# Middle phase of a three-phase layer kernel: 128-column score weights and a new engine order

### Which function is being tuned?

```
normed = ln(hidden) * g1 + b1
scores = sigmoid(normed @ Wr + br)
k = round(0.15 * 64) = 10            # the 10 nodes of a graph with the lowest scores
idx = top_k(-scores, k)
q, kk, v = normed @ Wq + bq, normed @ Wk + bk, normed @ Wv + bv      # 12 heads of 32
attn_out = softmax(q kk^T / sqrt(32)) v @ Wo + bo                    # used at picked nodes
pooled = sum(scores / (sum(scores) + 1e-6) * normed)
mix_out = (normed + scores * pooled) @ Wm + bm                       # used at all other nodes
h = hidden + where(picked, attn_out, mix_out)
```

### What does the change do?

The stationary operand of the score product becomes 128 columns wide instead of 120 (the eight columns more are zeros or are not read in the result). `lists` moves on VectorE from the end of a pass to before `kv_low` of product 5. The normalizing calls for the next tokens (`first_norm`, `z_high`, `z_low`) are put together earlier in ScalarE's and VectorE's orders. On TensorE `mix` and `scatter` of tile 3 come ahead of the logits and of key product 0; before they stood between key products 0 and 1.

```diff
-        GSTEP = KC * ROWQ + KC * PICK
+        GSTEP = KC * P + KC * PICK
...
 (ScalarE, body)
                     score_exp(nx)
                     kv_high(nx, 0)
+                if norm:
+                    for t in range(TILES):
+                        first_norm(ah, t)
+                if proj:
                     kv_high(nx, 1)
                 if norm:
                     for t in range(TILES):
-                        first_norm(ah, t)
+                        z_high(ah, t)
                 if proj:
                     kv_high(nx, 2)
                 if main:
                     exp(s)
-                if norm:
-                    z_high(ah, 0)
...
-                if norm:
-                    z_high(ah, 3)
...
 (VectorE, body)
                 if main:
                     q_low(s)
+                if tail:
+                    finish(prev, 2)
                 if norm:
                     stats(ah)
                 if tail:
-                    finish(prev, 2)
+                    finish(prev, 3)
                 if proj:
                     logits(nx)
                     kv_low(nx, 0)
                     sigmoid(nx)
-                if tail:
-                    finish(prev, 3)
-                if proj:
                     kv_low(nx, 1)
-                if main:
-                    score_max(s)
-                if proj:
-                    kv_low(nx, 2)
-                if main:
-                    score_norm(s)
-                if proj:
-                    compare(nx)
                 if norm:
                     z_low(ah, 0)
-                if proj:
-                    kv_low(nx, 3)
-                if norm:
                     z_low(ah, 1)
-                if proj:
-                    kv_low(nx, 4)
-                if main:
-                    pT_low(s)
+                if main:
+                    score_max(s)
                 if norm:
                     z_low(ah, 2)
-                if proj:
+                    z_low(ah, 3)
+                if proj:
+                    kv_low(nx, 2)
+                if main:
+                    score_norm(s)
+                if proj:
+                    kv_low(nx, 3)
+                    compare(nx)
+                    kv_low(nx, 4)
+                if main:
+                    pT_low(s)
+                if proj:
+                    lists(nx)
                     kv_low(nx, 5)
-                if norm:
-                    z_low(ah, 3)
                 if main:
                     ctx_low(s)
                 if proj:
                     kv_low(nx, 6)
                 if main:
                     rows_low(s)
-                if proj:
-                    lists(nx)
...
 (TensorE, scores)
-                        st = lambda t: t[:, GSTEP * g + ROWQ * k:GSTEP * g + ROWQ * k + ROWQ]
-                        last = three(X[0:ROWQ, c], st(qh), st(ql), kh[:, s % 2, k, c], kl[:, s % 2, k, c],
+                        st = lambda t: t[:, GSTEP * g + P * k:GSTEP * g + P * k + P]
+                        last = three(X[:, c], st(qh), st(ql), kh[:, s % 2, k, c], kl[:, s % 2, k, c],
...
 (TensorE, body)
                 if tail:
-                    mix(prev, 2)
-                    scatter(prev, 2)
+                    for t in (2, 3):
+                        mix(prev, t)
+                        scatter(prev, t)
                 if proj:
                     log_of(nx)
                     kv(nx, 0)
-                if tail:
-                    mix(prev, 3)
-                    scatter(prev, 3)
-                if proj:
                     kv(nx, 1)
```

More of the change, by code:

```diff
@@ L1458, in body @@
                     kv_high(nx, 0)
-                    kv_high(nx, 1)
                 if norm:
@@ L1463, in body @@
                 if proj:
+                    kv_high(nx, 1)
+                if norm:
+                    for t in range(TILES):
+                        z_high(ah, t)
+                if proj:
                     kv_high(nx, 2)
@@ L1472, in body @@
                     scatter_out(s)
-                if norm:
-                    z_high(ah, 1)
                 if proj:
@@ L1478, in body @@
                     pT_high(s)
-                if norm:
-                    z_high(ah, 2)
                 if proj:
                     kv_high(nx, 5)
-                if norm:
-                    z_high(ah, 3)
                 if main:
@@ L1670, in body @@
                     sigmoid(nx)
-                if tail:
-                    finish(prev, 3)
-                if proj:
                     kv_low(nx, 1)
+                if norm:
+                    z_low(ah, 0)
+                    z_low(ah, 1)
                 if main:
                     score_max(s)
+                if norm:
+                    z_low(ah, 2)
+                    z_low(ah, 3)
                 if proj:
@@ L1681, in body @@
                 if proj:
+                    kv_low(nx, 3)
                     compare(nx)
-                if norm:
-                    z_low(ah, 0)
-                if proj:
-                    kv_low(nx, 3)
-                if norm:
-                    z_low(ah, 1)
-                if proj:
                     kv_low(nx, 4)
@@ L1692, in body @@
                     pT_low(s)
-                if norm:
-                    z_low(ah, 2)
                 if proj:
+                    lists(nx)
                     kv_low(nx, 5)
-                if norm:
-                    z_low(ah, 3)
                 if main:
```

### What did one profiled run look like?

How to read it: one execution, slowest core, us unless ns; L and a number is a source line. 1 busy time by engine, 2 the same in 40 slices (tenths; PEclk the granted TensorE clock), 3 DMA queues, 4 the chain that set the end, 5 groups by cost and what they waited for, 6 DMA issues and landing times. The chain is left out here.

```text
span 2030.4 us, 51154 instructions
## 1 busy us (share of the span) xinstructions
PE 1843.6 (91%) x22162; PEld 1135.5 (56%) x22162; DVE 1227.7 (60%) x2535; ACT 772.6 (38%) x1242; POOL 409.1 (20%) x473
## 2 busy tenths in 40 slices
PE   5999999999558988988988983999999999999999
PEld 2566666666435666666666652555555555555554
DVE  5777777777575666665666545555555555554554
ACT  3455454554234444444444323223222222222221
POOL 3565665656410100100100000000000000000000
PEclk9999999999769999999999986999999999999999
DMA  3112212121120111111111005011111111111100
GB/s 102 55 44 70 71 46 73 49 66 39 50 102 17 40 56 33 54 42 33 63 33 33 32 17 176 32 47 48 47 47 46 46 46 48 66 65 54 47 16 32
DMA packets 88954, 105.77 MB, mean 52 GB/s; under 512 B 25651, under 2 KB 88246, under 8 KB 88758
## 3 DMA queue, kind: packets, MB, share of 16 engines
q1 hardware_dynamic: 88758, 102.87, 15.8%
HBM read 65.11 MB, written 37.75 MB: 51 GB/s over the span
## 5 line engine op out<-in xcount | busy, mean ns | idle before, releaser
L885 ACT ACTIVATE mlp_act<-mlp_u_ps,mlp_u_bias,mlp_u_scale 128x512 f32<-128x512 f32 x192 | 149.2, 777 | 519.0 <-PE mlp_u_ps L1074 519.0
L963 DVE TENSOR_SCALAR mlp_act_high<-mlp_act,mlp_act_scale 128x512 f16<-128x512 f32 x192 | 93.4, 486 | 357.5 <-ACT mlp_act L885 271.2
L1091 PE MATMUL mlp_y_ps<-mlp_w_high,mlp_act_high 128*128 128x384 f16 x768 | 250.4, 326 | 1.3 <-DVE mlp_w_low L955 1.3
L1093 PE MATMUL mlp_y_ps<-mlp_w_high,mlp_act_low 128*128 128x384 f16 x768 | 250.4, 326 | 0.0
L1092 PE MATMUL mlp_y_ps<-mlp_w_low,mlp_act_high 128*128 128x384 f16 x768 | 250.4, 326 | 0.0
L1073 PE MATMUL mlp_u_ps<-mlp_zT_low,mlp_w_high 128*128 128x512 f16 x576 | 219.3, 381 | 0.0
L1072 PE MATMUL mlp_u_ps<-mlp_zT_high,mlp_w_high 128*128 128x512 f16 x576 | 219.3, 381 | 0.0
L1074 PE MATMUL mlp_u_ps<-mlp_zT_high,mlp_w_low 128*128 128x512 f16 x576 | 219.2, 380 | 0.0
L965 DVE SCALAR_TENSOR_TENSOR mlp_act_low<-mlp_act,mlp_act_scale,mlp_act_high 128x512 f16<-128x512 f32 x192 | 144.3, 751 | 6.8
L840 POOL TENSOR_SCALAR mlp_minus_mean<-mlp_mean_var 128x4 f32<-128x4 f32 x16 | 3.7, 234 | 660.9 <-DVE mlp_mean_var L928 660.9
L278 POOL TENSOR_TENSOR gnn_scores<-gnn_scores,gnn_row_max 128x768 f32<-128x768 f32 x64 | 94.3, 1474 | 167.7 <-DVE gnn_row_max L477 167.7
(11 more groups left out here) (347 smaller groups left out, 5050.7 us busy)
## 6 DMA issues: line engine op xcount, KB each, us to landing
gnn_x_in<-in_x_dram SPq DMA_DIRECT2D x16, 768.0 KB, 4.6
x_dram<-gnn_x_out SPq DMA_DIRECT2D x16, 768.0 KB, 4.5
mix_x_in<-x_dram SPq DMA_DIRECT2D x16, 768.0 KB, 6.0
h_dram<-mix_h_out SPq DMA_DIRECT2D x16, 768.0 KB, 4.3
mlp_h_in<-h_dram SPq DMA_DIRECT2D x16, 768.0 KB, 4.5
mlp_x_in<-x_dram SPq DMA_DIRECT2D x16, 768.0 KB, 7.0
out_dram<-mlp_out SPq DMA_DIRECT2D x16, 768.0 KB, 8.2
mlp_w_staging<-in_L_ffn_W_dram SPq DMA_DIRECT2D x6, 768.0 KB, 8.5
```

Of the source, the lines that this page charges most:

```text
L885: s_.activation(act32[:, c % 2, :], u_ps[c % BANKS][:], ACT.Gelu, bias=ubias[:, c:c + 1], scale=us[:, 0:1]).then_inc(gelu_done, 1)
L1091: mm(y, ah[:, c % RING, tk], w2h[:, c, :], start=c == 0, stop=False)
L1093: last = mm(y, al[:, c % RING, tk], w2h[:, c, :], start=False, stop=c == FC - 1)
```

### What were the times without the change?

| what | value |
|---|---|
| time, median of 3 (lowest to highest) | 2028.18 us (2027.7 to 2028.56) |
| the profiled execution: its own time, its span | 2032.23 us, 2030.4 us |
| busy over the span | PE 91%, DVE 60%, ACT 38%, POOL 20% |
| granted clock in 800 to 920 us (middle phase) | 1.00 in every stretch of 20 us |
| one pass of the middle phase | 37.7 us: `picked` starts at 734.5 and, 8 passes later, at 1036.2 |
| VectorE in one such pass, us each | z low 0.61, k low 0.75, v low 0.55, row max 0.69, subtraction 0.69, row sum 0.68, normalizing 0.69, three comparisons 1.2, p low 0.65, four context lows 1.65 |

### Faster or slower?

Change in run time: -3.0%.

The changed kernel takes 1967.66 us (1965.27 to 1969.08, four runs) against 2028.28 us: a ratio of 0.970, 95% interval 0.9683 to 0.9717, 60.6 us less. The graph attention and the MLP are as they were: in the two traces the first picked matmul starts at 619.8 and 618.7 us, and from the MLP's first matmul to the end it is 787.3 and 787.1 us. The mixer lost the time. An undisturbed pass of it, that is, the usual one among those in which TensorE's granted clock doesn't fall, went from 37.47 to 33.76 us, read from the first picked matmul to the next. (The 37.7 us given ahead are a mean over eight passes, of which one took 38.57 us; by the first picked matmuls, at 734.54 and 1035.38 us, that mean is 37.6 us.)

The account below looks back on a forecast made before the run. TensorE was taken to bound the middle phase: up to 5.8 us a pass removed, 2.5 us given back by VectorE, net 3.3 us, over some 15 passes 49 us. Forecast 1980 us, between 1962 and 1999.

Parts of the forecast that it names:

- The 37.7 us given ahead: Middle phase (mixer): length of a pass before the change, of which TensorE waits 3.9 us in three places.
- the load of 120 columns sets the score product's pitch, and 128 columns make it 29 ns: Score product, 72 matmuls: the 120-column load sets their 55 ns pitch; 29 ns at 128 columns, 1.9 us less a pass.
- all of these 1.9 us lie on TensorE's path: Score product: the whole 1.9 us saved by wider weights was claimed to shorten TensorE's path in each pass.
- almost all of the 2.1 us for the lists goes: Pick lists on VectorE: moved ahead of value product 5's low part, they end TensorE's wait, almost all of 2.1 us.
- VectorE's new order makes TensorE wait 2.5 us a pass elsewhere: VectorE's queue: new TensorE waits of 1.0 us for k low 2, 0.75 for p low, 0.8 for v low 5.
- a pass gained 3.71 us and not 3.3: Middle phase: the predicted net gain was 3.3 us a pass, up to 5.8 us removed less 2.5 us of new waits.
- the gain is 15 passes times one number: Middle phase: the net 3.3 us a pass, over some 15 passes, was to give 49 us.
- late statistics from GpSimd might turn the sign: first_norm ahead of k high 1 waits for GpSimd; k low 1 comes late, new waits reach 6.5 us, about 2039 us; slower 0.03.

### Why was the prediction right, and where its sizes were off?

The main cause of the 60.6 us: TensorE bounds the mixer, and its path lost the wait for the pick lists and half of the score product. With these two edits alone, the lists earlier on VectorE and 128 columns of score weights, the kernel took 1981.4 us against 2031.5 us beside it, 50.1 us less. The new places of mix and scatter on TensorE, with VectorE's finish calls beside them, gave most of the rest (1971.1 us with them). The regrouped z calls and comparisons took another 0.32 us off a pass, a difference that the times don't resolve.

Step by step an undisturbed pass goes so: 37.47 us before; 36.44 with the lists moved; 34.62 with the wide weights too; 34.08 with mix and scatter of tile 3 ahead of the logits and VectorE's finish calls moved (0.37 of the gain is the wait for the copy); 33.76 with the z calls and comparisons regrouped. That is 1.03 + 1.82 + 0.54 + 0.32 = 3.71 us.

- That the load of 120 columns sets the score product's pitch, and 128 columns make it 29 ns: right. The pitch went from 54.7 to 29.2 ns, 1.84 us a pass against 1.9 predicted. The load rows of the two kernels (busy us in all, mean ns), first of before, then of after, show that 128 columns load faster than 120:

```profile
L1823 PEld LDWEIGHTS mix_chain_ps<-mix_k_low,mix_q_high 128*120 128x120 f16 x384 | 51.8, 135 | 0.0
```

```profile
L1813 PEld LDWEIGHTS mix_chain_ps<-mix_k_low,mix_q_high 128*128 128x128 f16 x384 | 33.8, 98 | 0.0
```

  The width is what counts here, not where the weights lie in memory: by the two programs their start moves from graph to graph by 780 bytes before and by 828 after, and the pitch hardly follows (52 to 55 ns before, 29 ns for every graph after).

  The Trainium skill, "TensorE: Matmul & The Clock Gate", section "Weight-path perf modes", says that the fast weight load is on for a full 128 columns that aren't float32, and was measured at about twice the speed. The trace agrees that 128 columns load faster. The factor of 1.87 from 54.7 to 29.2 ns is that of the matmuls' pitch, not of the load alone: in the same kernel the picked product's matmuls, of 26 and 6 moving columns over 128-column weights, start 25 ns apart.

- That all of these 1.9 us lie on TensorE's path: right in the old order, where the wide weights alone made an undisturbed pass 1.85 us shorter. In the new order it is mostly not so: with 120 columns put back in the changed kernel a pass was 34.31 us against 33.76, a loss of only 0.55 us. The scores then came 1.8 us later and row max still stood behind two z lows (low parts of the next tokens' normalized values); TensorE's new wait of 1.16 us for key product 2's low part vanished in exchange.

- That almost all of the 2.1 us for the lists goes: right for that wait, but the move pays only half by itself. Alone it took 1.03 us off a pass, since value product 5's low part came to stand behind the lists and TensorE waited 0.98 us for it.

- That VectorE's new order makes TensorE wait 2.5 us a pass elsewhere: the right three waits, and this is the mis-sized term. Key product 2 cost 1.16 us (predicted 1.0), the probabilities 0.52 (0.75), value product 5 0.47 (0.8): 2.15 us. So a pass gained 3.71 us and not 3.3, over 15 passes 6 us of the 12 us by which the forecast of 1980 us was too high.

- That the gain is 15 passes times one number: that left two things out. One is the phase's ends. In the traces 3.0 us more went between the last picked product and the MLP's first matmul (58.4 us before, worked out from 1184.7 and 1243.1 us, and 55.4 after, from 1123.15 and 1178.5), 1.84 of them the score product of the sixteenth step. The other is the clock. Of the thirteen passes between the first and the last, two took 38.98 and 38.57 us in the profiled run of before; in both TensorE ran at 0.50 right after the wait for the lists. The rows (us of the stretch, then busy time of PE, PEld, DVE, ACT and POOL, granted clock, DMA share, GB/s): what follows the wait in the first, then the wait and what follows in the second.

```profile
659.00:662.00 3.00, 3.00 (x33) 2.32 (x30) 1.63 (x3) 1.43 (x2) 0.00 (x0) 0.50 0.02 5
...
916.00:921.90 5.90, 3.83 (x30) 2.63 (x29) 3.07 (x16) 1.59 (x2) 0.00 (x0) 0.99 0.01 3
921.90:924.90 3.00, 3.00 (x48) 2.37 (x49) 1.01 (x2) 0.77 (x2) 0.00 (x0) 0.50 0.00 0
```

  The changed kernel has no such pass. How many of them the other runs of before had isn't known, since only one run has a trace; that run, at 2032.2 us, was 4 us over the median.

- That late statistics from GpSimd might turn the sign, through a late low part of key product 1: they didn't, but half of the mechanism was there. ScalarE's timeline after, the four first norms and the high part of key product 1:

```profile
798.63 2.50 ACT L1373 ACTIVATE mix_h<-mix_x_in,mix_minus_mean_rstd,mix_rstd 128x384 f32<-128x384 f32 x4 [0.76 <-POOL mix_minus_mean_rstd L1344]
801.04 0.67 ACT L1400 ACTIVATE mix_k_high<-mix_proj_ps,mix_k_bias 128x512 f16<-128x512 f32 x1
```

  ScalarE waited 0.76 us for the statistics. TensorE went on from key product 1 at 798.93 us, but its high part came at 801.04, behind the four norms, and its low part, for which VectorE had stood idle 2.83 us, at 801.8. TensorE was in the score product and key product 2 meanwhile, and its new waits came to 2.15 us and not to 6.5. How much of the 1.16 us for key product 2 comes from this place of the norms on ScalarE and how much from VectorE's own order isn't shown: no run moves the one without the other.

### What carries over to other kernels?

An engine's fixed order of calls is a queue: before a call is moved, ask what then stands behind it. Here the lists' move alone turned 2.07 us of waiting into 0.98 us at another place, and in the order that hid the scores behind other work a saving of 1.84 us was worth 0.55. A float16 stationary operand of 120 columns was worth padding to 128 with 64 moving columns. With 384 moving columns the 104-column loads of this kernel (127 to 132 ns) stay hidden: those matmuls start 163 ns apart, as do the ones with 384 moving columns over 128-column weights. Other widths weren't tried. And removing a short idle stretch of TensorE that comes in each pass is worth more than its length if the clock falls after it.

### What did the runs show of the hardware that was not expected?

The 2.07 us wait for the lists could cost 1.2 to 1.5 us more, by the granted clock. With the wide weights alone nine of the thirteen passes between the first and the last took 36.8 to 37.2 us in place of 35.62; with the lists put back at the end of the changed kernel nine of thirteen took 36.7 to 36.8 in place of 35.27. In each of these eighteen passes, and in none of the eight others, TensorE lost half its clock after it had stood nearly idle (in one 0.66 us busy of 2.70), 1.2 GHz for 2.4, within the first microseconds of the work that followed; in one such pass its 30 query matmuls took 2.00 us in place of 1.09. In the five kernels with the lists moved ahead, the changed one among them, TensorE doesn't wait there, and no such pass shows it. The same wait didn't always bring it: in the kernel before, at a pass of 37.47 us, only two such passes were longer. So the two edits, wide weights and lists moved, which save 19.8 and 22.5 us alone, saved 50.1 us together. What decides in which passes the clock falls stays open.

The Trainium skill, "TensorE: Matmul & The Clock Gate", section "HAM oscillation — how this bites in real kernels", tells of a wait for a transfer in each turn of a loop that makes the next turn start at the low clock, each time. The trace agrees that a low clock can follow a wait that comes in each turn; here the wait is one of 2.07 us for VectorE, and the clock fell in some passes only.
